# Four-layer transformer in one kernel: the start and the output bias of the token-built feed-forward stages

**Profile.** The page is one execution under the profiler, slowest core; times in us unless marked ns, Lnnn a source line. Parts: engine busy times, 40 slices in busy tenths (PEclk is TensorE's granted clock), DMA queues, the critical chain, the costliest instruction groups (busy, mean ns, idle before and its releaser), DMA issues. The chain is left out here.

```text
span 2366.1 us, 42546 instructions
## 1 busy us (share of the span) xinstructions
PE 2160.6 (91%) x16848; PEld 993.9 (42%) x16848; DVE 1644.7 (70%) x2063; ACT 1360.5 (58%) x2659; POOL 186.1 (8%) x371
## 2 busy tenths in 40 slices
PE   5899999999989699999889999999998979999988
PEld 2232333233334222222346666666666534444443
DVE  5999999999944699999455555555555275555553
ACT  3689888988873378888644444444444232222233
POOL 3000000000005100000000000000000020000000
PEclk7899999999999789999999999999999989999998
DMA  4000000001000200010000000000000015445510
GB/s 141 12 13 6 12 15 13 6 13 31 2 1 0 87 22 26 11 42 2 1 4 1 4 5 5 1 5 20 1 1 1 1 45 125 117 118 125 123 43 18
DMA packets 48100, 72.07 MB, mean 30 GB/s; under 512 B 10597, under 2 KB 35046, under 8 KB 43953
## 3 DMA queue, kind: packets, MB, share of 16 engines
q1 hardware_dynamic: 45908, 67.98, 10.9%
q10 hardware_dynamic: 668, 1.04, 0.1%
q0 software_dynamic: 1344, 0.52, 0.1%
HBM read 61.70 MB, written 7.88 MB: 29 GB/s over the span
## 5 line engine op out<-in xcount | busy, mean ns | idle before, releaser
L875 ACT ACTIVATE a0p<-ps 128x512 f32<-128x512 f32 x1024 | 542.1, 599 | 113.8 <-PE ps L779 99.5
L885 DVE TENSOR_REDUCE a0nm<-ps 128x2 f32<-128x1024 f32 x512 | 587.5, 1213 | 13.3 <-PE ps L759 11.1
L793 PE MATMUL ps<-a0p,a0vst 128*32 128x256 f32 x4096 | 328.4, 392 | 25.9 <-ACT a0p L875 14.2
L875 ACT ACTIVATE a1p<-ps 128x512 f32<-128x512 f32 x512 | 274.8, 595 | 76.1 <-PE ps L779 67.9
L885 DVE TENSOR_REDUCE a1nm<-ps 128x2 f32<-128x1024 f32 x256 | 294.8, 1213 | 14.6 <-PE ps L759 13.8
L779 PE MATMUL ps<-a0qm,a0k 32*128 32x512 bf16 x1024 | 273.6, 387 | 0.1
L1626 DVE TENSOR_REDUCE canm<-ps 128x1 f32<-128x128 f32 (+7 forms) x256 | 182.0, 752 | 115.2 <-PE ps L1463 114.6
L759 PE MATMUL ps<-a0k,a0q 32*128 32x512 bf16 x1024 | 203.8, 396 | 29.3 <-DVE a0nm L885 21.8
L1855 ACT ACTIVATE ex_s<-ps 128x512 f32<-128x512 f32 x128 | 76.5, 597 | 254.0 <-PE ps L1810 254.0
L1570 ACT ACTIVATE cap_long<-ps,canm 128x1024 f32<-128x1024 f32 (+3 forms) x128 | 121.6, 953 | 174.6 <-DVE canm L1626 174.6
L759 PE MATMUL ps<-a1k,a1q 64*128 64x512 bf16 x512 | 150.3, 404 | 27.0 <-DMA a1k<-a1mask 14.9
(11 more groups left out here) (305 smaller groups left out, 2691.1 us busy)
## 6 DMA issues: line engine op xcount, KB each, us to landing
ex_wb<-ex_w_dram SPq DMA_DIRECT2D x62, 512.0 KB, 6.2
a0parts<-a0parts_sb SPq DMA_DIRECT2D x8, 384.0 KB, 3.5
a1parts<-a1parts_sb SPq DMA_DIRECT2D x8, 384.0 KB, 3.5
f2wg<-in_ex_gate SPq DMA_DIRECT2D x32, 64.0 KB, 1.8
f2wu<-in_ex_up SPq DMA_DIRECT2D x32, 64.0 KB, 1.9
f2wd<-in_ex_down SPq DMA_DIRECT2D x32, 64.0 KB, 1.9
mod_w<-in_L_wmod SPq DMA_DIRECT2D x4, 384.0 KB, 6.3
a0q<-a0parts SPq DMA_DIRECT2D x62, 24.0 KB
```

What stands on the lines that cost most here:

```text
L793: last = pe.matmul(R.ps[32 * j:32 * j + 32, 6, cols], vst[:, g, s, j * HG // 4, :], p[:, s % 2, j, cols], start=(g == 0 and s == 0 and hal ...
L875: act.activation(p[:, s % 2, e, :], R.ps[:, score_bank(n), :], ACT.Exp).then_inc(exp_done, 1)
L885: dve.tensor_reduce(nm[:, u % 2, tb, 2 - 2 * z:4 - 2 * z, hf], R.ps[:, bank:bank + 2, :], X_AXIS, ALU.max, negate=True).then_inc(bank_free, 1)
```

**Old kernel.**

- three runs: 2362.99, 2367.34, 2368.45 us
- the profiled execution: 2368.22 us, span 2366.1 us
- TensorE (PE) busy: 2160.6 us, 91%
- VectorE (DVE) busy: 1644.7 us, 70%
- ScalarE (ACT) busy: 1360.5 us, 58%
- GpSimd (POOL) busy: 186.1 us, 8%
- feed-forward of layer 0: about 739 to 783 us of the span
- feed-forward of layer 3: about 2320 us to the end
- granted TensorE clock, 746 to 749 us: 0.50
- granted TensorE clock, 752 to 755 us: 1.00
- granted TensorE clock, 2325 to 2328 us: 0.50
- granted TensorE clock, 2334 to 2340 us: 0.50
- granted TensorE clock, 2343 to 2346 us: 1.00

**Reference program.**

```python
# every layer; c and wmod are its own
mod = (silu(c) @ wmod).reshape(2, 6, 1, 128)
sa, ca, ga, sb, cb, gb = (mod[:, i] for i in range(6))
ga, gb = (sign(g) * max(abs(g), 0.25) for g in (ga, gb))
h = layernorm(x) * (1 + ca) + sa
x = x + ga * attention(h)
h = layernorm(x) * (1 + cb) + sb
x = x + gb * feed_forward(h)

# feed-forward of layers 0 and 3 (x here is h: 2 x 1024 tokens x 128, H = 512)
def feed_forward(x, W1, b1, W2, b2, scale):
    lt = x[:, 1:17, :]
    even, odd = lt[:, ::2, :], lt[:, 1::2, :]
    m1 = (even[:, :4, :, None] * odd[:, :4, None, :]).reshape(B, 512, 128)
    m2 = (even[:, 4:, :, None] * odd[:, 4:, None, :]).reshape(B, 128, 512)
    h = einsum('bsd,hd->bsh', x, W1) + scale * einsum('bsd,bhd->bsh', x, m1) + b1
    h = gelu(h)
    return einsum('bsh,oh->bso', h, W2) + scale * einsum('bsh,boh->bso', h, m2) + b2
```

**Change tried.** The stage turns the second batch entry's tokens after the first four products instead of before them, into other banks (4 and 6), and forms the second outer products after the second group of products. The variance of the last chunk is issued behind the first turn. In front of layer 1 GpSimd waits for two of layer 0's four effective weights before it clears operands. The output bias, times the gate, is added to x ahead, so that the update of a chunk is one VectorE operation instead of two.

```diff
 class Join:
-    def __init__(self):
+    def __init__(self, last_later=False):
         self.norm, self.ready, self.prepare = None, None, None
+        self.last_later = last_later
 ...
 # at the end of on_pe of diff_out_stage and of out_stage
         join.norm.variance(pe, 2)
-        join.norm.variance(pe, 3)
+        if not join.last_later:
+            join.norm.variance(pe, 3)
 ...
 # lora_stage
-    W.rows_done = done
+    W.rows_done, W.eff = done, eff
 ...
-                last = pe.transpose(R.ps[0:8, 2 * b, i * C:(i + 1) * C], lt, R.ident[:])
+                last = pe.transpose(R.ps[0:8, 4 + 2 * b, i * C:(i + 1) * C], lt, R.ident[:])
 ...
-                if n == 2:
-                    pe.wait_ge(copied, 2)
 ...
         turn(0)
+        rows.variance(pe, 3)
         outers(0)
-        turn(1)
         pe.wait_ge(eff, 1)
         ups(0)
-        outers(1)
+        turn(1)
         pe.wait_ge(S.out, n0 + 2)
         ups(1)
+        outers(1)
         pe.wait_ge(eff, 2)
         downs(0)
 ...
         effective(0, 1)
+        gate = R.gate[:, (layer * 2 + 1) * B:(layer * 2 + 2) * B]
+        dve.tensor_scalar(lift[:], gate, b2[:], None, ALU.mult).then_inc(lifted, 1)
         effective(1, 0)
         effective(1, 1)
         if join:
             join.prepare(dve)
+        dve.wait_ge(lifted, 1)
+        for b in range(B):
+            dve.tensor_scalar(R.x[:, b], R.x[:, b], lift[:, b:b + 1], None, ALU.add).then_inc(lifted, 1)
         for c in range(NC):
             b, t = chunk(c)
             dve.wait_ge(down, c + 1)
-            dve.tensor_scalar(tmp[:, c, :], R.ps[:, 4 + c, :], b2[:], None, ALU.add).then_inc(biased, 1)
-            dve.wait_ge(biased, c + 1)
-            dve.scalar_tensor_tensor(R.x[:, b, t], tmp[:, c, :], mod_cols(R, layer, 1, b)[2], R.x[:, b, t],
+            dve.wait_ge(lifted, 2 + b)
+            dve.scalar_tensor_tensor(R.x[:, b, t], R.ps[:, 4 + c, :], mod_cols(R, layer, 1, b)[2], R.x[:, b, t],
                                      ALU.mult, ALU.add).then_inc(done, 1)
 ...
-        after_a0, after_lora, after_a1, after_mix = Join(), Join(), Join(), Join()
+        after_a0, after_lora, after_a1, after_mix = Join(last_later=True), Join(), Join(), Join()
 ...
             def prepare(pool):
                 pool.wait_ge(*A0.finished)
+                pool.wait_ge(WL.eff, 2)
                 init_operands(A1, 0)(pool)
                 init_operands(A1, 1)(pool)
 ...
-        after_causal, after_experts, after_linear = Join(), Join(), Join()
+        after_causal, after_experts, after_linear = Join(), Join(), Join(last_later=True)
```

More of the change, by code:

```diff
@@ L1094, in lora_stage @@
     hid = sb("hid", [C, 2, HB, CW])
-    tmp = sb("tmp", [C, NC, CW])
-    turned, copied, spread, outer, eff, up, act_done, down, biased, done = (
-        sem(n) for n in ("turned", "copied", "spread", "outer", "eff", "up", "act", "down", "biased", "done"))
+    lift = sb("lift", [C, B])
+    turned, copied, spread, outer, eff, up, act_done, down, lifted, done = (
+        sem(n) for n in ("turned", "copied", "spread", "outer", "eff", "up", "act", "down", "lifted", "done"))
     if join:
         join.ready = [(done, c + 1) for c in range(NC)]
-    W.rows_done = done
+    W.rows_done, W.eff = done, eff
     S, n0 = R.norm_sems, rows.n0
@@ L1187, in expand @@
             dve.wait_ge(turned, b + 1)
-            dve.tensor_copy(pairs[:, b].rearrange("p i c -> p (i c)"), R.ps[0:8, 2 * b, 0:2 * C]).then_inc(copied, 1)
+            dve.tensor_copy(pairs[:, b].rearrange("p i c -> p (i c)"), R.ps[0:8, 4 + 2 * b, 0:2 * C]).then_inc(copied, 1)
             dve.wait_ge(copied, b + 1)
```

**After the run.** Run time stayed within half a per cent, down by 0.22%.

The changed kernel takes 2360.68 us (median, 2358.11 to 2365.76) against 2366.27 us for the kernel before, measured again beside it (2362.21 to 2368.61). The ratio is 0.9978, 95% interval 0.9972 to 0.9984: by the ratio 5.2 us less, between 3.8 and 6.6 us. The forecast was 2364.0 us, 3.3 us less.

What follows compares the result with a forecast made beforehand. It took both feed-forward stages to be bound by TensorE: 1.4 us saved in layer 3, 2.4 in layer 0 and 0.8 at the end made 4.6, less 1 to 2 for the clock, leaving 3.3: 2364.0 us, range 2357.0 to 2368.5.

Steps and rivals of the forecast that it cites:

- The stages are bound by TensorE: Both feed-forward stages, layers 0 and 3: after their first products TensorE shows no idle time to speak of.
- the first wait in both: TensorE's wait for the spread tokens ahead of the first outer product: 1.29 us in layer 3, taken as 1.3 in layer 0.
- the second wait: TensorE's wait for h before the second turn, filled by the new order: 0.30 us in layer 3, 1.28 in layer 0.
- the tail: End of the span: the bias addition of 0.75 us behind the last product goes, 0.8 us saved.
- The clearing lengthened the h write in layer 0: Layer 0: the h write took 1.34 us while GpSimd was clearing, which lengthened the 1.28 us wait before the second turn.
- The bias additions to x lie in VectorE's idle time: The replacement for the bias addition at the end, about 2.5 us of VectorE work, falls in that engine's idle time.
- The clearing, moved some 15 us, still ends before layer 1 loads operands: GpSimd's clearing ahead of layer 1: starting some 15 us later, it should still finish before operands are loaded.
- The clock takes 1 to 2 us back: Both stages: products starting sooner meet more of the slow 1.2 GHz stretches, taking 1 to 2 us off the saving.
- its most likely outcome: Whole kernel: a time within 0.2% of before, chance 0.53; faster by over 0.2% had 0.40, slower 0.07.
- The 1 us more that each stage's first eight product instructions were to lose: Layers 0 and 3: with products starting sooner, more of a slow stretch falls on them, about 1 us in each stage.
- Four slow stretches of 3.4 us each: Both stages, behind both outer products: four clock falls of 3.4 us replace 7.6 us of losses and eat the gain.
- a longer one in layer 1's attention: Its shifted start holds 1.2 GHz one stretch longer; with four falls in the stages and clearing colliding with VectorE, 2372.5 us.

**Why the prediction was right in direction and short in size.**

The main cause of the measured gain is idle time of TensorE that is gone. The change took the wait ahead of the first outer product from 1.28 to 0.17 us in layer 0 and from 1.29 to 0.16 us in layer 3, and the wait before the second turn from 1.28 and 0.30 us to none: 1.11 + 1.13 + 1.28 + 0.30 = 3.8 us. The last variance, moved behind the first turn, no longer waits 0.22 us for its square, 0.4 us in both stages. The last update behind the last product of the span is one operation instead of two, 0.8 us; the two second turns, now in the stream of products, are shorter by 0.17 us each, 0.3 us. Together 5.3 us, against 5.2 us measured (3.8 to 6.6). That such idle time is paid was shown from the other side: with VectorE copies added ahead of the spreading in the kernel before, TensorE idled 2.7 us longer, these stages took 2.8 us longer in the trace and the kernel 2.8 us more (0.5 to 5.4).

The totals of the parts do not single this cause out. The new order alone, with bias and clearing as before, was 6.2 us faster (4.0 to 8.0), where its terms give 4.5; bias and clearing alone were 5.2 us faster (3.1 to 7.3), where theirs give 1.8; and with only the last variance put back the changed kernel still was 4.3 us faster than before (2.4 to 6.4), though 2.7 us of idle time had come back. The two parts measured alone add up to 11.4 us, the whole to 5.2. The cause rests on the waits read in every trace and on the added wait.

- *The stages are bound by TensorE, and the first wait in both, the second wait and the tail are removed; sum 4.6 us.* Right, term by term: 2.2 + 1.6 + 0.8 us in the traces. Left out were the 0.3 us of the shorter turns and the 0.4 us that the last variance had waited for its square.
- *The clearing lengthened the h write in layer 0, and moving it later pays there.* With bias and clearing changed alone, the h write fell from 1.34 to 0.55 us and the wait from 1.28 to 0.30. In the changed kernel the move is worth nothing that shows, which the prediction did not say: with the new order but the clearing early the kernel was 6.6 us faster than before (4.3 to 9.0), no less than the whole change, and the wait was gone as well. The write took 0.83 us there, so a long write under the new order was not seen. By the Trainium skill, SBUF — State Buffer, section "Who interferes with whom", a VectorE operation of this kind can take the port pair that it shares with GpSimd, and whichever starts first then blocks the other for its whole instruction. The traces agree in kind: such writes took 0.74 to 1.34 us in the kernel before with the clearing beside them, 0.55 us without it; which engine held the ports they do not show.
- *The bias additions to x lie in VectorE's idle time, about 2.5 us of work.* Right in place, not in size: they took 3.09 us in layer 0 and 1.41 in layer 3. In layer 0 they ended 2.7 us before the update that needs them, but that margin came from second products at 1.2 GHz. With the last variance put back, where those products ran at full speed, they ended only as the update started, 0.3 us after its product; TensorE did not wait for it.
- *The clearing, moved some 15 us, still ends before layer 1 loads operands.* It moved 19 us and ended at 783.5 us. TensorE's wait for layer 1's first score product was not longer (14.46 us, 14.91 before).
- *The clock takes 1 to 2 us back, since more products meet 1.2 GHz once they start sooner.* This term failed; it made the forecast 3.3 instead of 4.6 us, and its most likely outcome a time within 0.2% of before, where 0.22% less was measured (0.16 to 0.28). In the changed kernel's own trace it seems true and more: the first eight product instructions of each stage and the eight behind the second outer products took 9.5 us more than at 2.4 GHz, against 7.4 before. But five traces of kernels with the old order lost 7.4, 3.6, 3.3, 5.9 and 5.3 us (mean 5.1), and five with the new order of turns 9.5, 4.8, 4.2, 5.0 and 3.4 us (mean 5.4): 0.3 us apart, with a spread of 6. The 1 us more that each stage's first eight product instructions were to lose did not come: they lost 2.0 us on average with either order. The step took its mechanism and its price from one trace; the same kernel, run again, had a span 5.8 us shorter with all waits the same. By the Trainium skill, TensorE: Matmul & The Clock Gate, section "What's actually happening", the same kernel shows a different number of slow products from run to run. These traces agree: 3.6 and 7.4 us were lost by the same program.
- *Four slow stretches of 3.4 us each, and a longer one in layer 1's attention, could eat the gain.* The profiled execution of the changed kernel did have all four, one behind each group of outer products. They cost 1.8, 3.1, 3.1 and 1.6 us, 9.5 and not 13.6. The one in layer 1 was longer too: 0.50 was granted from 798.5 to 842.8 us, before from 801 to 842, and from its first score product to layer 2's first product it took 0.4 us more. The span was 5.3 us shorter than in the first trace of before, and 0.5 us longer than in the second.

What stays open is the rest of what bias and clearing gave alone, 5.2 us where their terms give 1.8. The trace of that kernel is of its slowest execution, 5.5 us above its median, and cannot place it. Part may be a slow stretch at the start of layer 2. Behind the same wait of 2.13 us, eight products took 5.37 us in all four traces of the kernel before and its variants, and 3.86 or 3.87 us in all six with a part of the change, 1.5 us apart. Before and changed:

```profile
1206.16 5.37 PE L1437 MATMUL ps<-h_res,a2qkv 128*128 128x512 f32 x8 [2.13 <-PEq L2262]
```

```profile
1206.44 3.86 PE L1444 MATMUL ps<-h_res,a2qkv 128*128 128x512 f32 x8 [2.13 <-PEq L2270]
```

Nothing in the change touches these products. Layer 1's attention gives much of it back: from its first score product to layer 2's first product it took 394.9 to 395.1 us in three traces of kernels without the change, and 395.5 to 396.2 us in the five with a part of it, none of them with work added. Adding 1.72 us of TensorE work in layer 1 neither took the slow stretch from the kernel before nor gave it to the changed one. In both traces the added work was paid where it stood (1.65 us longer). The total of the kernel before agrees with that (from 2.6 us less to 1.9 us more); that of the changed kernel does not (8.3 us less than before, 5.2 to 11.4, over five executions). How much of the 5.2 us of the whole change is this stretch is not settled. The 5.3 us of the terms lie inside the measured interval without it.

**What to carry to other kernels.**

Where TensorE waits for a short chain of another engine, look at what stands in front of the chain's first product: a 1.1 us variance product put behind a 0.4 us transposition took 1.1 us of idle time out twice, and 0.2 us that the product itself had waited, at no cost. When two causes lie ahead of one wait (here clearing and order), undo each alone before giving both a price, and look at which execution the trace is of: one came from the slowest of eleven. And price a clock effect only from several traces: in one trace it was 2 us against the change, over five on each side 0.3.

**What the runs showed that had not been expected.**

The program unchanged gave spans of 2366.1 and 2360.3 us in two profiled executions. Of the 5.8 us, 3.8 us are products of the two stages that met 1.2 GHz in one and not in the other; this spread is larger than the change. The start alone varies: the first score product of layer 0's attention began between 46.7 and 49.9 us in the ten traces. Totals of variants that differ by 1 to 2 us were not told apart by their times, while their waits were exact to 0.1 us in every trace.

The granted clock also fell behind the second outer products with TensorE busy throughout, in the changed kernel over layer 0's second products (windows view, the number behind POOL's):

```profile
750.00:754.00 4.00, 4.00 (x13) 2.09 (x12) 2.96 (x6) 2.16 (x4) 1.76 (x1) 1.00 0.00 0
754.00:758.00 4.00, 4.00 (x8) 2.00 (x7) 3.15 (x5) 0.00 (x0) 3.88 (x3) 0.51 0.00 0
```

TensorE was busy 4.00 of 4.00 us in both rows; what stood at the boundary were outer products with 8 rows. In both traces of the kernel before the clock stayed at 1.00 behind layer 0's second outer products; with work added in layer 1, which comes later, the products there took 5.07 instead of 3.70 us. Filling waits did not by itself keep the clock up.
